# Feed-forward weight conversion begun at the first slot of the program

**Profiler page.** One profiled execution on the slowest core, in us unless ns is written; L12 is line 12 of the kernel. 1 busy time (PEld: TensorE's weight loads), 2 busy tenths in 40 slices (PEclk: granted clock), 3 DMA queues, 4 the chain that ended last, 5 costly groups with the idle time before them and its releaser, 6 DMA issues. The chain is left out here.

```text
span 2632.7 us, 38490 instructions
## 1 busy us (share of the span) xinstructions
PE 2441.3 (93%) x13312; PEld 1796.6 (68%) x13312; DVE 2344.6 (89%) x1876; ACT 1796.2 (68%) x3817; POOL 1850.8 (70%) x939
## 2 busy tenths in 40 slices
PE   5658579999999999999999999999999999988888
PEld 4435347777777777777777777777777777756777
DVE  0689999999999999999999999999999999999431
ACT  3666677778776867777786877777686877756231
POOL 3677788786877778786877878687777878666110
PEclk9878789999999999999999999999999999989999
DMA  3768565757666585756657575756658575645333
GB/s 116 215 182 247 162 204 168 215 180 203 190 189 211 159 246 168 219 179 196 203 171 228 160 230 172 211 184 198 196 178 238 171 214 172 198 143 156 108 111 102
DMA packets 252978, 486.47 MB, mean 185 GB/s; under 512 B 30448, under 2 KB 162288, under 8 KB 248688
## 3 DMA queue, kind: packets, MB, share of 16 engines
q1 hardware_dynamic: 252784, 484.02, 61.6%
HBM read 432.78 MB, written 51.12 MB: 184 GB/s over the span
## 5 line engine op out<-in xcount | busy, mean ns | idle before, releaser
L918 POOL TENSOR_TENSOR u<-dx,bcs 128x1024 f32<-128x1024 f32 x512 | 1251.4, 2458 | 146.0 <-DVE ah_ps L710 142.8
L710 DVE TENSOR_TENSOR_SCAN ah_ps<-ah_ps,u 128x1024 f32<-128x1024 f32 x512 | 1171.4, 2288 | 66.9 <-ACT ah_ps L479 54.3
L479 ACT ACTIVATE ah_ps<-delta,neg_a 128x256 f32<-128x256 f32 x2048 | 863.6, 470 | 466.4 <-DVE hc L701 454.4
L1013 PE MATMUL job_ps<-xs,ring 128*128 128x256 f32 x2816 | 661.6, 386 | 2.5 <-DVE xs L701 2.5
L701 DVE TENSOR_TENSOR hc<-ah_ps,bcs 128x1024 f32<-128x1024 f32 x512 | 621.6, 1214 | 7.4
L1013 PEld LDWEIGHTS job_ps<-xs,ring 128*128 128x128 f32 x2816 | 523.8, 190 | 134.0 <-issue 65.5
L1013 PE MATMUL job_ps<-rn,ring 128*128 128x256 f32 x2048 | 500.1, 394 | 13.4 <-issue 7.0
L1013 PEld LDWEIGHTS job_ps<-rn,ring 128*128 128x128 f32 x2048 | 388.8, 195 | 120.2 <-issue 62.6
L1113 PE MATMUL y_ps<-hc,pick 128*32 128x256 f32 x4096 | 346.4, 405 | 97.9 <-DVE hc L701 97.9
L1013 PE MATMUL job_ps<-h_sb,ring 128*128 128x256 f32 x1408 | 327.4, 384 | 1.0 <-DVE h_sb L704 1.0
L918 POOL TENSOR_TENSOR xc<-xc,taps 128x512 f32<-128x512 f32 x192 | 245.2, 1277 | 89.3 <-ACT xc L547 79.2
(11 more groups left out here) (91 smaller groups left out, 2291.8 us busy)
## 6 DMA issues: line engine op xcount, KB each, us to landing
ring<-ffn_d SPq DMA_DIRECT2D x224, 512.0 KB, 4.4
ring<-in_blocks SPq DMA_DIRECT2D x208, 512.0 KB, 5.5
dx<-dx_d SPq DMA_DIRECT2D x512, 128.0 KB, 3.8
delta<-delta_d SPq DMA_DIRECT2D x512, 127.5 KB, 4.0
bcs<-bc_d SPq DMA_DIRECT2D x64, 256.0 KB, 7.7
delta_d<-e_sb SPq DMA_DIRECT2D x16, 1024.0 KB, 6.5
dx_d<-v_sb SPq DMA_DIRECT2D x64, 256.0 KB, 3.7
ring<-ffn_d SPq DMA_DIRECT2D x32, 384.0 KB, 6.8
```

What stands on the lines that cost most here:

```text
L479: ins = nc.scalar.activation(ah_ps[k // 2 % 2][:, g], delta[:, e % 2, g], ACT.Exp, scale=neg_a[:, G * e + g, m:m + 1])
L710: nc.vector.tensor_tensor_scan(ah, ah, flat(u[:, v % DEEP]), 0.0, ALU.mult, ALU.add).then_inc(s["scan"], 1)
L918: nc.gpsimd.tensor_tensor(out_, a, b_, op).then_inc(s_out, 1)
L1013: return nc.tensor.matmul(to, lhs, rhs, start=(k == 0), stop=(k == n - 1))
```

**Old kernel.**

| what | value |
|---|---|
| time, median of 3 | 2637.95 us (2636.95 to 2639.77) |
| the profiled execution's own time | 2634.49 us |
| its span | 2632.7 us |
| PE busy | 2441.3 us (93%) |
| DVE busy | 2344.6 us (89%) |
| ACT busy | 1796.2 us (68%) |
| POOL busy | 1850.8 us (70%) |
| DMA | 486.47 MB, mean 185 GB/s |

**Reference program.**

```python
# 1. attention part: a selective scan (E = 1024 channels, N = 16 states)
rn = resid * rsqrt(mean(resid * resid) + EPS) * norm_w
skip, x_in = rn @ skip_w.T, rn @ in_w.T
x = silu(conv(x_in));  delta = softplus(x @ wd1.T @ wd2.T + wd2_b)
h = exp(delta * A) * h + (delta * x) * B_l        # step by step over the tokens
y = (sum_n(h * C_l) + x * W_D) * silu(skip);  resid + y @ out_w.T
# 2. cross part: a WKV recurrence over the tokens, keys x, values ctx
# 3. feed-forward (HID = 1408)
W = (wq.astype(float32) - 128.0) * scale[:, None]  # gate, up and down
down(silu(gate(x)) * up(x))
```

**Patch.** Load, conversion and store of the 17 pieces keep their distance from each other (7 slots from piece to piece, conversion 5 and store 6 slots after the load). Their first slot moves from 0 to -128. Nothing else is touched: piece p is now loaded in slot -128 + 7p, converted in slot -123 + 7p and stored in slot -122 + 7p, so that the last store stands in slot -10.

```diff
-RAW, RAW_DVE, RAW_STORE = 7, 5, 6
+RAW_0 = -2 * SLOTS
+RAW = 7
+RAW_DVE = 5
+RAW_STORE = 6
...
                     for p in range(len(F_PIECES)):
-                        if SLOTS * i + k == RAW * p:
+                        if SLOTS * i + k == RAW_0 + RAW * p:
                             load_raw(p)
-                        if SLOTS * i + k == RAW * p + RAW_STORE:
+                        if SLOTS * i + k == RAW_0 + RAW * p + RAW_STORE:
                             store_raw(p)
...
                     for p in range(len(F_PIECES)):
-                        if SLOTS * i + k == RAW * p + RAW_DVE:
+                        if SLOTS * i + k == RAW_0 + RAW * p + RAW_DVE:
                             convert(p)
```

**Estimate beforehand.** Bounds: a dependent chain from batch 0's refinement to the first exponential, then VectorE from 93 to 350 us. 2638 + 50 (ramp) - 23 (conversions and DMA waiting removed) = 2665 us; predicted 2664, range 2643 to 2682 us.

**After the run.** New time over old: 1.0165, so slower.

| what | before | after |
|---|---|---|
| time, median | 2638.49 us (2636.95 to 2639.77, four runs) | 2680.77 us (2677.3 to 2686.5, four runs) |
| ratio, 95% interval | | 1.0165 (1.0152 to 1.0179) |
| span of the profiled execution | 2632.7 us | 2675.5 us |
| DVE busy | 2344.6 us | 2343.3 us |
| PE busy | 2441.3 us | 2435.6 us |

The kernel became 42 to 44 us slower (by the medians and by the ratio) with the same work on every engine. The slices of the changed kernel's page (a fortieth of the span, 66.9 us each) show that the time went at the start: in the first one TensorE's busy share is 0 tenths, where it was 5 before.

The account below looks back on a forecast made before the run.

Parts of the forecast that it names:

- the start is a chain behind the refinement: Ramp: dependent steps from batch 0's refinement at 16.6 us to the first exponential at 83.2 us; delaying it moves everything behind.
- nine conversions stand ahead of the refinement: Ramp, VectorE's queue: conversions 0 to 8 at about 5.7 us each put the refinement at 68 us instead of 16.6.
- the +50 us of the forecast: Ramp: everything behind batch 0's refinement moves by about 50 us, entered as +50 in the sum.
- the other eight pieces run beside the chain: Ramp, behind the refinement: at 5.7 us each they end near 115 us, ahead of the delta store, and cost nothing more.
- what the scan's stretch gives back: Stretch from 93 to 350 us, VectorE the limit: removing 17 to 20 us of conversions credits 20 to 25 us in all.
- The waiting of the DMA queue: Busy stretch: some of this waiting goes with the conversions, counted within the credit of 20 to 25 us.
- The sum 2638 + 50 - 23: Whole kernel: time before, plus the ramp's delay, less the credit for the busy stretch, giving 2665 us.

**Why the prediction had the sign and the ramp, and missed the size.**

The measured outcome: beginning the conversions with the first slot made the kernel slower, 2638.49 to 2680.77 us, ratio 1.0165 (1.0152 to 1.0179). The forecast was 2664 us with a range of 2643 to 2682 us. The direction was right; the size was not: 26 us of loss forecast, 42 measured, 1 us inside the upper end of the range.

The main cause of the loss is that nine of the 17 conversions now stand ahead of the refinement of batch 0's root mean square (three short instructions of VectorE, 1.3 us, that finish the factor of the first norm) in VectorE's queue, and that SyncE, which issues the DMAs, works off the pieces one at a time. The refinement had its input at 16.7 us and started at 63.0 us (16.6 before); everything of the start hangs on it, and the scan's first exponential moved from 83.2 to 132.4 us. With only those nine pieces in the ramp and the other eight left where they had been, the kernel took 2682.1 us beside 2636.79 us of the kernel before: the whole loss. What the move gave back later is small, some 7 of the 49 us.

It is not the only queue that held the start. With all 17 pieces in the ramp but the refinement moved ahead of them, the kernel still took 2670.15 us: SyncE reached the load of the weights for the first delta projection only at 80.2 us, and that projection started at 85.8 us instead of 57.1; SyncE's remaining pieces cost another 13.8 us between it and the first exponential. With the refinement ahead and only nine pieces in the ramp it took 2650.55 us. The two holds overlap in time, so that undoing one gives back only what it is longer than the other.

Point by point:

- That the start is a chain behind the refinement, so that what delays it delays everything: right. From the refinement to the first exponential it was 66.6 us before and 69.4 us after. It is not only a chain behind the refinement, though: with the refinement back at 16.9 us the first exponential still came at 125.8 us, held by SyncE's queue, which the forecast counted only for the pace of the pieces.
- That nine conversions stand ahead of the refinement and each costs a landing plus a conversion, 5.7 us with the issues, with the first at about 21 us: right in kind and nearly in size. The first conversion was at 19.5 us, the pace 5.36 us; the refinement came at 63 us and not at 68. So the refinement was 46.4 us late and not 51; the chain behind it took 2.8 us more than before, and the two misses nearly cancel in the +50 us of the forecast. DMA wasn't saturated meanwhile (busy 0.56 to 0.62 of the time). The Trainium skill says in "DMA: Bandwidth & Descriptors", "Anatomy of one DMA — SWDGE (gpsimd) path", that a DMA's semaphore wait is done by the issuing sequencer before dispatch. The trace agrees for the loads that SyncE issues here: each is issued 0.36 to 0.37 us behind a store that had waited for its conversion.
- That the other eight pieces run beside the chain, end near 115 us ahead of the delta store and cost nothing more: right for the time, not in the detail. The last was stored at 124.7 us, behind the delta store at 120.9 us, and the chain from the refinement to the first exponential took 69.4 us, against 68.4 us with only nine pieces in the ramp. But with only nine the kernel took 2682.1 us, no less than with all 17. The sum of the ramp, +50 us, came out at +49.2 us.
- The step that failed is what the scan's stretch gives back: 20 to 25 us (23 in the sum), a price of one to one for 17 to 20 us of VectorE's time and some waits of the DMA queue on top. VectorE's time was right: the 17 conversions take 19.6 us in the trace of the kernel before, though the median of 0.866 us that it cites would give only 14.7 us. But the changed kernel gave back only about 7 us. With the conversions left out altogether the kernel before became only 3.8 us faster (ratio 0.9983, 0.9974 to 0.9993); in its trace the stretch from the first to the ninth gating product shrank from 281.0 to 274.4 us, with VectorE busy 14.1 us less and waiting for ScalarE's exponentials 21.3 us instead of 14.1. The prediction took VectorE, busy 241.1 of 257.0 us, for a limit that moves one to one. In that stretch the scan also waits for the exponentials, and about half of the time that the conversions took would have been idle anyway. The 16 missing microseconds of the forecast are this term: 23 - 7. That no such gain was to be had doesn't depend on the ramp: leaving out the conversions, their transfers and their waits gained 2 to 7 us in all.
- The waiting of the DMA queue that the forecast counted as a part of the gain: SyncE waited 83.7 us for conversions in the kernel before, and with all of it gone, together with the conversions, the kernel gained only those 3.8 us. So at most a few us of that waiting cost time.
- The sum 2638 + 50 - 23 is 2665 us; the forecast was given as 2664. That changes nothing.

TensorE's clock doesn't explain the loss: it was granted 0.50, the lower level, 1.2 GHz, from 20 to 60 us while the engine had nothing to do, but the first 64 matmuls on the normed input took 15.73 us before and after, and from 10 us to the first exponential TensorE was busy 51.4 us before and 51.1 us after.

**What to carry to other kernels.**

Idle engines at the start of a program don't make work that is moved there free: look in each in-order queue, the DMA issuer's too, for what the first chain still needs, and put it ahead. Here one refinement of 1.3 us stood behind 43 us of load, convert, store, and putting it ahead was not enough while the DMA issuer's queue kept its order (2670.15 us). A load that is issued only after the previous store makes each piece cost a full landing, 5.4 us for 0.7 us of work. And before crediting work that leaves a busy engine, see what that engine waits for in the same stretch: at 94% busy, 14 us less work shortened it by 6.6 us. A kernel that leaves the work out altogether shows about how much any new place for it can gain, here 2 to 7 us.

**What the runs showed of the hardware.**

The same conversion of 128x1024 elements took 0.69 us in each of the nine pieces from 19.5 to 62.4 us, while GpSimd was idle, and 1.16 and 1.40 us at 92.18 and 98.24 us of the changed kernel, where additions of GpSimd run beside it; in the scan's stretch of the kernel before the mean of 14 was 1.21 us.

The changed kernel's timeline:

```profile
91.52 1.26 POOL L921 TENSOR_TENSOR xc<-xc,taps 128x512 f32<-128x512 f32 x1
...
92.18 1.16 DVE L836 TENSOR_SCALAR h_sb<-h_sb 128x1024 f32<-128x1024 int32 x1 [4.83 <-DMA h_sb<-in_ffn]
...
97.83 1.26 POOL L921 TENSOR_TENSOR xc<-xc,taps 128x512 f32<-128x512 f32 x1 [3.37 <-ACT xc L550]
98.24 1.40 DVE L836 TENSOR_SCALAR h_sb<-h_sb 128x1024 f32<-128x1024 int32 x1 [4.90 <-DMA h_sb<-in_ffn]
```

The kernel before, at the longest conversion and at one that began ahead of GpSimd's instruction:

```profile
215.46 2.35 POOL L918 TENSOR_TENSOR u<-dx,bcs 128x1024 f32<-128x1024 f32 x1
215.62 2.74 DVE L833 TENSOR_SCALAR h_sb<-h_sb 128x1024 f32<-128x1024 int32 x1
...
262.73 0.68 DVE L833 TENSOR_SCALAR h_sb<-h_sb 128x1024 f32<-128x1024 int32 x1
...
262.84 1.69 POOL L918 TENSOR_TENSOR xc<-xc,taps 128x512 f32<-128x512 f32 x1
```

The length of a conversion follows from which of the two began first. A conversion that began while an instruction of GpSimd ran ended 0.54 to 0.57 us after that instruction did, in all 11 such cases of the kernel before and in both of the changed kernel shown here (91.52 + 1.26 = 92.78 us and 93.34 us). Where the conversion began first it kept its 0.68 us, and GpSimd's instruction took 1.69 us instead of the usual 1.26 to 1.27. By this, an estimate: of the 19.6 us of conversions in the kernel before, 19.6 - (16 x 0.69 + 0.42) = 8.1 us were waits for GpSimd, which the trace counts as busy time of VectorE.

The Trainium skill, "GPSIMD Engine Reference", "1. Specifications", lists GpSimd's SBUF interfaces as shared with VectorE, with contention for VectorE's instructions in a mode that uses two ports. The trace agrees in kind: 0.69 against 1.16 to 1.40 us. All 17 conversions together took VectorE 19.6 us in the scan's stretch of the kernel before and 12.8 us in the ramp of the changed one.
